# Start of a four-batch attention kernel: constants and loads issued in another order, batch 1 prepared inside the first unit

### What does this kernel compute?

```python
def xattn(values, keys, query, mask, Wv, Wk, Wq, Wo, bo):     # values = keys = ctx, query = layernorm(x)
    v, k, q = (einsum('nshd,ed->nshe', t.reshape(N, S, 16, 16), W) for t, W in ((values, Wv), (keys, Wk), (query, Wq)))
    energy = where(mask == 0, -1e20, einsum('nqhd,nkhd->nhqk', q, k))
    attn = softmax(energy / sqrt(256), axis=-1)
    return einsum('nhql,nlhd->nqhd', attn, v).reshape(N, S, 256) @ Wo.T + bo

x = x + tanh(g_xattn[0]) * xattn(ctx, ctx, layernorm(x), mask, ...)
x = x + tanh(g_ffn[0]) * ffn(layernorm(x), ...)               # self-attention, then experts
```

### Which lines change?

Three things move. The first constants (`ident`, `bd_q`, `bd_k`) are issued ahead of mask and context of batch 0. ScalarE waits for the context of batch 0 before it issues the ten loads that it issued at once, and the 18 later constants (`load_consts`) move from step 2 to step 4 of unit 0, the values of batch 0 from the start to step 5 of unit -1. Batch 1 is loaded at step 9 of unit -1 and prepared from step 0 of unit 0; batch 2, prepared from step 5 before, follows from step 8. `STACK_AT` is 6.

```diff
             run(-1, beside((0, "fold_queries", 0), (0, "load_x", 0), (0, "load_context", 0), (0, "prep_a", 0),
-                           (3, "load_x", 1), (5, "load_context", 1), (5, "stack_a", 0), (0, "load_va", 0),
-                           (8, "spread_va", 0), (8, "prep_a", 1), (9, "fold_rest", 0)))
-            run(0, beside((2, "load_consts", 0), (13, "gates", 0), (0, "load_x", 2), (3, "load_context", 2),
-                          (5, "prep_a", 2), (4, "stack_a", 1), (9, "load_va", 1), (12, "load_x", 3),
-                          (14, "load_context", 3), (15, "empty_rows", 0)))
+                           (5, "stack_a", 0), (5, "load_va", 0), (8, "spread_va", 0),
+                           (9, "fold_rest", 0), (9, "load_x", 1), (9, "load_context", 1)))
+            run(0, beside((4, "load_consts", 0), (13, "gates", 0), (0, "prep_a", 1), (4, "load_x", 2),
+                          (7, "load_context", 2), (8, "prep_a", 2), (STACK_AT, "stack_a", 1), (9, "load_va", 1),
+                          (12, "load_x", 3), (14, "load_context", 3), (15, "empty_rows", 0)))
...
             def load_context(b):
                 wait(sp, bias_row_done, b)
                 wait(sp, key_done, b)
-                sp.dma_start(mask_i, a["mask"][b].partition_broadcast(P)).then_inc(mask_in, 16)
-                sp.dma_start(ctx_t[:], a["ctx_t"][b]).then_inc(ctx_t_in, 16)
                 if b == 0:
                     for dst, name in first_consts:
                         sp.dma_start(dst, a[name]).then_inc(first_in, 16)
+                sp.dma_start(mask_i, a["mask"][b].partition_broadcast(P)).then_inc(mask_in, 16)
+                sp.dma_start(ctx_t[:], a["ctx_t"][b]).then_inc(ctx_t_in, 16)
...
         @block.scalar
         def _(act):
+            act.wait_ge(ctx_t_in, 16)
             for dst, name in fold_consts:
                 act.dma_start(dst, a[name]).then_inc(fold_in, 16)
             for t, name in constant_rows:
                 act.dma_start(t[MASK_ROW:ROWS_EXP, :, :].bitcast(U16), a[name]).then_inc(rows_set, 16)
```

### What did one profiled run look like?

How to read it: one execution, slowest core, us unless ns; L and a number is a source line. 1 busy time by engine, 2 the same in 40 slices (tenths; PEclk the granted TensorE clock), 3 DMA queues, 4 the chain that set the end, 5 groups by cost and what they waited for, 6 DMA issues and landing times. The chain is left out here.

```text
span 850.3 us, 13946 instructions
## 1 busy us (share of the span) xinstructions
PE 704.2 (83%) x4696; PEld 420.0 (49%) x4697; DVE 520.0 (61%) x1174; ACT 397.0 (47%) x708; POOL 274.7 (32%) x362
## 2 busy tenths in 40 slices
PE   0376989789989989979988888874199999999992
PEld 0221322323322323544544444533199999999992
DVE  2456887589889987778777775734623333333330
ACT  1223767356656656645555454530334444444430
POOL 3333344122322412312221201201435555555542
PEclk9756999999999999999999998975589999999997
DMA  8699336611820620623845613421013322223321
GB/s 146 217 313 262 129 117 170 180 50 32 241 71 3 182 79 2 181 82 110 234 144 169 169 57 125 153 72 50 13 34 51 50 45 49 47 47 50 50 38 19
DMA packets 48287, 89.91 MB, mean 106 GB/s; under 512 B 9208, under 2 KB 33788, under 8 KB 47072
## 3 DMA queue, kind: packets, MB, share of 16 engines
q1 hardware_dynamic: 34346, 63.66, 26.1%
q0 software_dynamic: 10944, 22.97, 12.6%
q10 hardware_dynamic: 2948, 2.66, 1.2%
HBM read 54.86 MB, written 34.15 MB: 105 GB/s over the span
## 5 line engine op out<-in xcount | busy, mean ns | idle before, releaser
L760 ACT ACTIVATE probs<-score_k 128x512 f32<-128x512 f32 (+3 forms) x512 | 248.0, 515 | 219.4 <-PE score_k L1209 109.9
L1026 DVE TENSOR_REDUCE neg_max<-score_q 128x1 f32<-128x512 f32 (+3 forms) x512 | 280.4, 580 | 91.7 <-PE score_q L1197 50.1
L1209 PE MATMUL score_k<-w 99*128 99x512 bf16 (+3 forms) x384 | 140.2, 365 | 18.6 <-DMA w<-max_rows 15.2
L1193 PE MATMUL score_q<-w 97*128 97x512 bf16 (+3 forms) x384 | 145.0, 380 | 12.4 <-DVE neg_max L1026 12.3
L1437 PE MATMUL up<-h_t,up_weights 128*128 128x128 f32 x1248 | 148.3, 278 | 0.0
L1437 PEld LDWEIGHTS up<-h_t,up_weights 128*128 128x128 f32 x1248 | 145.2, 195 | 0.1
L1193 PEld LDWEIGHTS score_q<-w 97*128 97x128 bf16 x384 | 38.6, 101 | 111.1 <-DVE neg_max L1026 75.5
L1556 DVE TENSOR_TENSOR g_t<-up,silu 128x512 f32<-128x512 f32 x39 | 27.0, 692 | 103.0 <-ACT silu L1474 103.0
L1468 ACT ACTIVATE up_weights<-w 128x2048 f32 x39 | 74.4, 1911 | 14.7 <-issue 10.1
L1381 POOL DMA_INDIRECT out<-y,rows_o x39 | 62.6, 1604 | 49.8 <-DVE y L1562 48.9
L1474 ACT ACTIVATE silu<-up 128x512 f32<-128x512 f32 x39 | 23.3, 597 | 112.7 <-PE up L1437 112.7
(11 more groups left out here) (188 smaller groups left out, 798.2 us busy)
## 6 DMA issues: line engine op xcount, KB each, us to landing
w<-in_w POOLq DMA_DIRECT2D x24, 512.0 KB, 5.1
w<-ka_d SPq DMA_DIRECT2D x3, 1536.0 KB, 12.3
w<-qa_d SPq DMA_DIRECT2D x3, 1536.0 KB, 11.9
x<-in_x SPq DMA_DIRECT2D x8, 512.0 KB, 7.1
ka_d<-w SPq DMA_DIRECT2D x4, 768.0 KB, 3.6
qa_d<-w SPq DMA_DIRECT2D x8, 384.0 KB, 5.8
qb_d<-w SPq DMA_DIRECT2D x8, 384.0 KB, 3.3
w<-qb_d SPq DMA_DIRECT2D x2, 1536.0 KB
```

What stands on the lines that cost most here:

```text
L760: nc.scalar.activation(probs[:, e % PT_QUADS, i, q0:S], score_k[n % SK_BUFS][:, q0:S], ACT.Exp, scale=SCALE[is_b(cc)]).then_inc(exp_done, 1)
L1026: nc.vector.tensor_reduce(neg_max[:, g, h * NT + i:h * NT + i + 1], score_q[n % SQ_BUFS][:, 0:width], AX.X, ALU.max, negate=True).then_inc ...
L1193: ins = nc.tensor.matmul(score_q[n % SQ_BUFS][:, 0:width], stacks(c)[0][0:ROWS_MAX, j, i * P:(i + 1) * P], stacks(c)[1][0:ROWS_MAX, kv(c, ...
L1209: ins = nc.tensor.matmul(score_k[n % SK_BUFS][:, q0:S], stacks(cc)[1][0:ROWS_EXP, kv(cc, h), kt * P:(kt + 1) * P], stacks(cc)[0][0:ROWS_EX ...
```

### How fast was the old version?

| what | us |
|---|---|
| median of 3 runs (lowest, highest) | 849.62 (848.93, 852.78) |
| the profiled execution: time, span | 852.12, 850.3 |
| TensorE (PE) busy in the span | 704.2 |
| VectorE (DVE), ScalarE (ACT) busy in the span | 520.0, 397.0 |
| PE busy in 0 to 50 us | 12.20 |
| PE busy in 50 to 100 us | 40.14 |
| PE busy in 100 to 150 us | 45.74 |
| ScalarE's ten DMA issues at the start | 0.72 to 5.41 |
| ScalarE's load of its function table | 5.43 to 6.71 |
| first context masked by VectorE | 10.01 to 11.30 |

### What happened to the run time?

The kernel now needs 1.8% more time.

The changed kernel takes 864.78 us (median of four executions, 862.62 to 869.29) against 849.27 for the kernel before on the same chip: 1.018 times as long, 95% interval 1.0131 to 1.0229, or 15.5 us more. The profiled execution is the longest of the four, 869.29 us with a span of 867.5. Its span is 17.2 us longer than that of the profiled execution before; TensorE's busy time grew by 4.2 us of these, from 704.2 to 708.4, and the rest is idle time. The clock is not the cause: the mean granted clock of the profiled execution is 0.927 against 0.916 before, and 0.906 to 0.913 in the other three, while executions of the kernel before at 0.911 to 0.915 took 850.4 to 853.9 us.

A forecast was written before the change was run, and what follows sets the result against it. Up to the first exponential, a chain of loads and waits, not TensorE, was taken as the bound. 5 us won there less 2 us of added work gave about 3 us (0.4%): 846.5 us, range 840 to 853.

The forecast's parts named there:

- The first constants land early and batch 0 is projected 5 to 7 us earlier.: Kernel start: bd_k, issued ahead of mask and context, lands at about 8 us; batch 0's projection starts 5 to 7 us earlier.
- The first score starts near 38 instead of 51.66.: Start of unit 0: with batch 1 no longer ahead in TensorE's program, the first score starts some 13 us earlier.
- VectorE stops for batch 1's x behind the late stacks, and the first maxima come at 57 to 58.: Unit 0: batch 1's loads queue behind 2.3 MB of stacks; VectorE stops after five score tiles; maxima at 57 to 58, not 64.91.
- Between maxima and first exponential lie 12 or 13 us, because the constants stand ahead of the second transposed copy.: Unit 0: the 10.6 us gap becomes issue time and grows to 12 or 13; first exponential at 70 or 71, not 75.52.
- From the first exponential on, only about 2 us of added work, in a unit that TensorE fills.: Rest of unit 0: half of batch 1's projection and its splitting remain, about 2 us; the rest of the kernel is unchanged.
- The forecast's strongest path to the slower side: Unit 0: batch 1's loads, then constants, keep the first exponential at 75, batches 1 and 2 still unpaid: 855 us; chance 0.19.

### Why was the prediction wrong?

The main cause: preparing batch 1 inside the first unit put two long waits into programs that run in order. TensorE stood 7.23 us because batch 1's x was loaded too late, and 10.14 us because ScalarE was issuing the 18 later constants ahead of a copy that TensorE needed. With batch 1's loads put back to their old steps and the constants issued at step 0 of the first unit, and nothing else, 864.8 us became 849.1, the time of the kernel before. The forecast was 846.5 us.

- *The first constants land early and batch 0 is projected 5 to 7 us earlier.* Right in kind and a little small: bd_k took 3.7 us from issue to landing instead of 18.7, and the projection started 7.7 us earlier, at 17.96 instead of 25.63. This half of the change costs nothing: with the new start order and batch 1 prepared ahead of the first unit again, the kernel took 848.7 us against 850.6 for the kernel before.
- *The first score starts near 38 instead of 51.66.* It started at 40.15, 11.5 us earlier, and the first row maximum came 13.2 us earlier, so the lead was there.
- *VectorE stops for batch 1's x behind the late stacks, and the first maxima come at 57 to 58.* The stop was named, and nearly the tile (VectorE had read six score tiles, not five), but its length was mis-sized: the maxima came at 64.11. x was issued at 36.73 and landed 14.2 us later, at 50.95; the late stacks, the last two parts of batch 0's stack, issued just ahead of it, landed at 45.13 and 49.66. With x and context issued at the old steps, where no engine waited for x, the maxima came at 57.96 and the kernel took 857.0 us; the forecast's time is that of a kernel without the stop. The Trainium skill, in the section "Queues, rings and completion order" of "DMA: Bandwidth & Descriptors", says that on each DMA engine descriptors are consumed in ring order. This trace agrees: x, mask and context landed at 50.95, 51.61 and 52.85, all behind the stacks.
- *Between maxima and first exponential lie 12 or 13 us, because the constants stand ahead of the second transposed copy.* The mechanism was right and the size short: 15.8 us. The 18 issues took 12.4 us, against 10.7 before, and ScalarE's copy, the projection and a score matmul of each kind came on top. With the constants issued at step 0 of the first unit, 4.2 us were left (65.16 to 69.39) and the kernel took 854.9 us.
- *From the first exponential on, only about 2 us of added work, in a unit that TensorE fills.* This is the step that failed in kind. The work was about right, TensorE was busy 35.6 us from the first exponential to unit 1 instead of 33.9, but the stretch grew from 36.95 to 45.46 us, 8.5 us more. The other 6.8 us are waiting, which the forecast put at nothing. The longest wait, 5.27 us, is for the second group's row maxima: two loads of 4 KB, issued from 93.33 on, directly behind six spills of batch 1 and two loads of batch 2 that the move had put at the steps just ahead, and landed at 98.39. Before, the same maxima landed at 88.50 and nothing waited. This cost does not go away with the two waits above: the stretch took 45.5 to 48.3 us in all five kernels that prepare batch 1 inside the first unit, and 36.4 to 37.0 in the kernel before and the two that prepare it ahead. With both waits removed it took 47.9 us, and so 11.0 of the 13.0 us by which the first exponential then came earlier were gone at unit 1.

The sum over these steps: the maxima came 6.6 us later than the 57.5 of the forecast, the stretch from them to the first exponential was 3.3 longer than 12.5, and what follows cost 8.5 instead of 2. These 16.4 us turn some 3.5 us of gain (5.5 at the first exponential, less 2) into the 12.9 us by which unit 1 started late. The forecast's strongest path to the slower side had the first two of these terms, x and then the constants holding VectorE and ScalarE, and a late batch 2 besides, but no wait for the second group's maxima; it was put at 855 us, and slower by over 0.5% at a chance of 0.19.

Why the start's gain does not show by itself: with the new start order and batch 1 prepared ahead of the first unit again, the first score stayed at 51.73 (51.66 before), since GpSimd stood until 33.84 for batch 0's values, which the same change had moved behind the first chain, with batch 1's mask in place since 28.39. With the values loaded at their old place in that kernel GpSimd began at 29.02, the first score came at 46.49 and the kernel took 846.9 us, 0.9951 of before.

### What carries over to other kernels?

A piece of work moved "beside" other work brings its waits along, into every engine's in-order program: list what each engine must have (a load, a copy, another engine's issues) at the new place, and when that lands. A load belongs to the step at which its queue is short, not to the step just before its use. Many DMA issues in a row are work for the engine that issues them, 12.4 us for 18 here, and belong where that engine has nothing that another waits for.

### What did the runs show of the hardware that was not expected?

- SyncE's loads took long with ten loads of ScalarE in flight at the start. Batch 0's values, behind the same six loads on SyncE's queue in both cases, were issued at 4.63 and landed at 23.32 with them; issued at 3.53, they landed at 10.19 when ScalarE's loads were held back. bd_k, 64 KB, took 18.7 us with them and 3.7 us without, but there it also stood ahead of mask and context. Which of the ten loads does it was not tried. The Trainium skill, in "Issuing engines are not separate DMA queues" of "DMA: Bandwidth & Descriptors", says that DMAs started by the scalar, sync or gpsimd engine run on the same 16 DMA engines and interleave; these landings agree.
- A DMA issue on ScalarE took 0.35 to 0.6 us in most places and 1.0 to 1.5 us for four issues in a row from 67.35 to 72.65 in the kernel after, with SyncE's spills and batch 2's x just issued. With the constants at step 0 of the first unit it took up to 2.08 us, and SyncE issued nothing in that stretch; what lengthens an issue was not tried.
